# Layer-1 cross-attention scores from f32 keys in two row halves of TensorE

### What does this kernel compute?

```python
h = _layernorm(x, ln2_w, ln2_b)
q = (h @ q_w + q_b).reshape(B, T, H, HD).transpose(0, 2, 1, 3)
k = (enc @ k_w + k_b).reshape(B, S, H, HD).transpose(0, 2, 1, 3)
v = (enc @ v_w + v_b).reshape(B, S, H, HD).transpose(0, 2, 1, 3)
attn = jnp.einsum('bhtd,bhsd->bhts', q, k) * scale
attn = jnp.where(enc_mask[:, None, None, :], neg, attn)
attn = jax.nn.softmax(attn, axis=-1)
ca = jnp.einsum('bhts,bhsd->bhtd', attn, v).transpose(0, 2, 1, 3).reshape(B, T, C)
x = x + ca @ out_w + out_b
```

### What does the change do?

Keys of layer 1 stay f32 (`k_t`), laid out so that rows 0 to 63 hold four heads of a unit and rows 64 to 127 the other four, with a row of ones for the negated maximum and a row for the mask. The scores of two chunks are four f32 matmuls of 64 rows and 224 columns, which alternate between the two row halves and write to two PSUM banks; nothing else is added to them. The folding of queries through the key weights (L998) is gone, as are the splits into rounded and remaining parts of keys and queries. The maxima come from f32r copies of keys and queries (`k_r`, `q_r`), again in row halves by turns. One exponential covers two chunks (896 columns). The value matmuls follow each pair of chunks, two pairs behind. The shift is turned by two matmuls into a row of each query block and added there by VectorE for all 128 rows.

```diff
+        q_rows = q_bd[:, :].rearrange("p (t u h s) -> p t u h s", t=2, u=UNITS, h=TILE_HEADS)
+        q_base, q_full = q_rows[:, 0], q_rows[:, 1]
+        q_r = sb("q_r", [128, UNITS, TILE_HEADS, S], F32R)
+        n4 = sb("n4", [128, 2, 128])
...
-        k_hl = sb("k_hl", [128, UNITS, T], F32R)
...
+        k_t = sb("k_t", [128, UNITS, T])
...
-        qk_hi = sb("qk_hi", [128, UNITS, PAIRS, S], F32R)
-        qk_lo = sb("qk_lo", [128, UNITS, PAIRS, S], F32R)
+        k_r = sb("k_r", [128, UNITS, T], F32R)
...
-                pe.matmul(dst, k_hl[:, u, keys], unit(qk_hi, u, 128), start=True, stop=False)
...
-            krow, q = ((ONE + 1, q_hi), (CA, q_lo))[layer]
-            pe.matmul(ps[0:KP, 2 + g % 3, 0:HS], c_hi[b][0:krow, keys], unit(q, u, krow), start=False, stop=True
+            pe.matmul(ps[0:KP, 2 + g % 3, 0:HS], c_hi[b][0:ONE + 1, keys], unit(q_hi, u, ONE + 1), start=False, stop=True
...
+        def exp_pair_act(act, p):
+            act.wait_ge(*upto("ca1.s", p + 1))
+            if p >= PAIR_DEPTH:
+                act.wait_ge(*upto("ca1.pv", p - PAIR_DEPTH + 1))
+            act.activation(pT_pair[p % PAIR_DEPTH].rearrange("p (j x) -> p j x", j=2),
+                           ps[0:KP, SCORE_BANKS[p % 2]:SCORE_BANKS[p % 2] + 2, 0:HS], ACT.Exp, scale=scale1
+                           ).then_inc(sem("ca1.p"), 1)
...
-        def value_pair_pe(pe, g):
-
-            u, c = g // NC, g % NC
+        def value_pair_pe(pe, n):
+            u, c = 2 * n // NC, 2 * n % NC + 1
...
+                    at = (t // 2 * 2 + (k + 1 - c)) * 2 * QT + t % 2 * QT
                     mm = pe.matmul(ps[TILE_COLS * t:TILE_COLS * (t + 1), 6 + u % 2, 0:QT],
-                                   vals[:, b, k, GROUPS * e + t, :], p[:, t * QT:(t + 1) * QT],
+                                   vals[:, b, k, GROUPS * e + t, :], pT_pair[n % PAIR_DEPTH][:, at:at + QT],
...
+        def cross1_pe(pe):
+            for p in range(NC * UNITS // 2):
+                u, c = 2 * p // NC, 2 * p % NC
+                scores1_pair_pe(pe, p)
+                if p >= 2:
+                    value_pair_pe(pe, p - 2)
+                if u + 1 < UNITS and c == LAST_PAIR:
+                    shift1_pe(pe, u + 1)
+                maxima1_pair_pe(pe, p + 1)
+                if 2 * p == PICKS_AT:
+                    pick_pe(pe, 0, None)
+                if 2 * p == LAST_PICKS_AT:
+                    pick_pe(pe, 1, 0)
+            value_pair_pe(pe, NC * UNITS // 2 - 2)
+            value_pair_pe(pe, NC * UNITS // 2 - 1)
+            keep_clock_pe(pe, 3, 4)
+            pick_pe(pe, 1, 1)
+            project_cross1_pe(pe)
...
+        def cross1_dve(dve):
+            maxima1_pair_dve(dve, 0)
+            for p in range(NC * UNITS // 2):
+                u, c = 2 * p // NC, 2 * p % NC
+                if u + 1 < UNITS and c == LAST_PAIR:
+                    negated1_dve(dve, u + 1)
+                    shift1_dve(dve, u + 1)
+                maxima1_pair_dve(dve, p + 1)
...
+        def query_rows_pool(pool, u):
             e, b = u // B, u % B
             pool.wait_ge(*upto("ca1.qs", e + 1))
-            pool.tensor_tensor(q_m[:, place(u), :, :],
-                               qT[:, 1 + e, b * SLOT:b * SLOT + S].unsqueeze(1).broadcast_to([128, PAIRS, S]),
-                               hmask2[:, :].unsqueeze(2).broadcast_to([128, PAIRS, S]),
-                               ALU.mult).then_inc(sem("ca1.qm"), 1)
-
-        def high_query1_act(act, u):
-            act.wait_ge(*upto("ca1.qm", u + 1))
-            act.copy(unit(qk_hi, u, 128), unit(q_m, u, 128)).then_inc(sem("ca1.qk"), 1)
-
-        def low_query1_pool(pool, u):
-            pool.wait_ge(*upto("ca1.qk", u + 1))
-            pool.wait_ge(*upto("ca1.qm", u + 1))
-            pool.tensor_tensor(unit(qk_lo, u, 128), unit(q_m, u, 128), unit(qk_hi, u, 128).bitcast(F32), ALU.subtract
-                               ).then_inc(sem("ca1.ql"), 1)
-
-        def query_bank(u, lo):
-            return (2, 5 - u)[lo] if u < B else 5
-
-        def context_queries1_pe(pe, u, lo):
-
-            if lo:
-                pe.wait_ge(*upto("ca1.ql", u + 1))
+            pool.tensor_tensor(q_base[:, u, :, :], spread(qT[:, 1 + e, of_tokens(b)]), head_rows(), ALU.mult
+                               ).then_inc(sem("ca1.qb"), 1)
...
+        def rounded_query1_act(act, u):
+            act.wait_ge(*upto("ca1.qb", u + 1))
+            act.copy(q_r[:, u, :, :], q_base[:, u, :, :]).then_inc(sem("ca1.qr"), 1)
+        def row_tile(t, j, u):
+            return t[half(j), u, :, :].rearrange("p h s -> p (h s)")
+        def piece1(i):
+            j, pair, k = i % 2, i // 2 // NB, i // 2 % NB
+            return j, pair, k, 2 * j + pair
+        def maximum1_pe(pe, u, i, bank):
+            j, pair, k, t = piece1(i)
+            pe.matmul(ps[0:QT, bank, 0:BLK], row_tile(q_r, j, u)[:, pair * QT:(pair + 1) * QT],
+                      k_r[half(j), u, k * BLK:(k + 1) * BLK], start=True, stop=True).then_inc(sem("ca1.piece"), 1)
+        def pair1(slot):
+            for i in (2 * slot, 2 * slot + 1):
+                yield 1 + i // MAXIMA, i % MAXIMA
...
+        def maxima1_pair_pe(pe, slot):
+            if slot >= (UNITS - 1) * MAXIMA // 2:
+                return
+            for u, i in pair1(slot):
+                g = pieces(1, u) + i
+                if i == 0:
+                    pe.wait_ge(*upto("ca1.qr", u + 1))
+                    pe.wait_ge(*upto("keys.r", NB * (u + 1)))
+                pe.wait_ge(*upto("ca1.free", g - 1))
+                maximum1_pe(pe, u, i, g % 2)
...
+        def shift1_pe(pe, u):
+            g = pieces(1, u) + MAXIMA
+            pe.wait_ge(*upto("ca1.neg", u + 1))
+            pe.wait_ge(*upto("ca1.free", g - 1))
+            for pair in range(2):
+                mm = pe.matmul(ps[:, g % 2, pair * QT:(pair + 1) * QT], n4[0:QT, pair, :], ident[0:QT, 0:QT],
+                               start=True, stop=True)
+            mm.then_inc(sem("ca1.piece"), 1)
+        def shift1_dve(dve, u):
+            g = pieces(1, u) + MAXIMA
+            dve.wait_ge(*upto("ca1.piece", g + 1))
+            dve.wait_ge(*upto("ca1.qb", u + 1))
+            dve.tensor_tensor(q_full[:, u, :, :].rearrange("p h s -> p (h s)"), ps[:, g % 2, 0:2 * QT],
+                              q_base[:, u, :, :].rearrange("p h s -> p (h s)"), ALU.add).then_inc(sem("ca1.free"), 1)
+        def scores1_pair_pe(pe, p):
+            u, c = 2 * p // NC, 2 * p % NC
+            if c == 0:
+                pe.wait_ge(*upto("keys.f", NB * (u + 1)))
+                pe.wait_ge(*upto("ca1.free", pieces(1, u + 1)))
+            if p < 2:
+                pe.wait_ge(*upto("vals.done", UNITS + 1 + p))
+            else:
+                pe.wait_ge(*upto("ca1.p", p - 1))
+            for k in range(2):
+                keys = slice((c + k) * KP, (c + k + 1) * KP)
+                for j in range(2):
+                    mm = pe.matmul(ps[0:KP, SCORE_BANKS[p % 2] + j, k * 2 * QT:(k + 1) * 2 * QT],
+                                   k_t[half(j), u, keys], row_tile(q_full, j, u), start=True, stop=True)
+            mm.then_inc(sem("ca1.s"), 1)
...
             pe.wait_ge(*upto("vals.done", 3))
             for k in range(MAXIMA // 2):
                 if k == 1:
                     pe.wait_ge(*upto("ca1.qs", 2))
                     pe.wait_ge(*upto("keys.f", 10))
-                first_maxima_pe(pe, 1, k)
+                first_pair1_pe(pe, k)
                 if k == 0:
                     keys_pe(pe, 11)
                 elif k == 1:
                     pe.wait_ge(*upto("keys.f", 11))
                     values_chunk_pe(pe, 4, (0, 1))
                 elif k == 2:
+                    values_chunk_pe(pe, 4, (2, 3))
+                elif k == 3:
                     pe.wait_ge(*upto("keys.f", 12))
-                    context_queries1_pe(pe, 0, 1)
-                    values_chunk_pe(pe, 4, (2,))
-                elif k == 3:
-                    context_queries1_pe(pe, 1, 0)
-                    values_chunk_pe(pe, 4, (3,))
-                    pe.wait_ge(*upto("vals.done", 4))
-                    context_queries1_pe(pe, 1, 1)
+                    values_chunk_pe(pe, 5, (0, 1))
                 elif k == 4:
-                    first_scores_pe(pe, 1, 0)
-                    pe.wait_ge(*upto("ca1.qlo", 1))
-                    values_chunk_pe(pe, 5, (0,))
+                    values_chunk_pe(pe, 5, (2, 3))
                 else:
-                    values_chunk_pe(pe, 5, (1,))
-                    for c in range(1, AHEAD):
-                        first_scores_pe(pe, 1, c)
-            values_chunk_pe(pe, 5, (2, 3))
-            shift_pe(pe, 1, 0)
-            keep_clock_pe(pe, 7, PAIR_CLOCK)
+                    keep_clock_pe(pe, 2, 3 * PAIR_CLOCK)
+            shift1_pe(pe, 0)
+            maxima1_pair_pe(pe, 0)
...
-            act.copy(k_hl[:, u, at], ps[:, KEY_BANKS[i], 0:BLK]).then_inc(sem("keys.hi"), 1)
```

(150 more changed lines are left out.)

159 lines of the change are left out of this document (63 added, 96 removed).

### What did one profiled run look like?

How to read it: one execution, slowest core, us unless ns; L and a number is a source line. 1 busy time by engine, 2 the same in 40 slices (tenths; PEclk the granted TensorE clock), 3 DMA queues, 4 the chain that set the end, 5 groups by cost and what they waited for, 6 DMA issues and landing times.

```text
span 212.9 us, 3822 instructions; the slowest of 8 cores (210.0 to 212.9 us)
## 1 busy us (share of the span) xinstructions
PE 196.2 (92%) x1488; PEld 158.6 (74%) x1488; DVE 117.0 (55%) x216; ACT 133.1 (63%) x254; POOL 75.0 (35%) x83
## 2 busy tenths in 40 slices
PE   0298979899999999999999999999989999999995
PEld 0295968678788888878887894798857766777694
DVE  4027866977866565743233347645877476670031
ACT  6226546578688776677994793866556556456522
POOL 7501037994423314241452463348960000000010
PEclk9999999999999999999999999999999999999999
DMA  5899890000000000000000000000000000000000
GB/s 89 285 302 330 150 312 30 3 3 2 0 3 0 0 0 0 3 0 0 0 5 0 0 0 3 0 0 3 2 0 3 0 3 0 3 0 5 0 0 15
DMA packets 3458, 8.27 MB, mean 39 GB/s; under 512 B 784, under 2 KB 1408, under 8 KB 3440
## 3 DMA queue, kind: packets, MB, share of 16 engines
q1 hardware_dynamic: 3152, 7.94, 12.9%
q10 hardware_dynamic: 288, 0.08, 0.2%
HBM read 7.96 MB, written 0.07 MB: 38 GB/s over the span
## 4 chain that ended last, share of the span: by engine, by line
PE 80%; DVE 11%; DMA 4%; ACT 2%; issue 1%; POOL 0%; ACTq 0%; DVEq 0%; POOLq 0%
PE ps L613 8%; PE ps L517 7%; PE ps L670 5%; PE ps L606 5%; PE ps L603 4%; PE ps L651 4%; PE ps L653 4%; PE ps L604 4%; PE ps L652 4%; DMA cols<-in_cols 4%; DVE pmax L544 3%; PE ps L345 3%; DVE pmax L537 3%; PE ps L1093 2%; PE ps L1092 2%; PE ps L289 2%
## 5 line engine op out<-in xcount | busy, mean ns | idle before, releaser
L623 ACT ACTIVATE pT<-ps 125x448 f32<-125x448 f32 x80 | 42.8, 544 | 25.5 <-PE ps L613 23.7
L544 DVE TENSOR_REDUCE pmax<-ps 112x1 f32<-112x500 f32 (+1 forms) x66 | 43.1, 677 | 20.5 <-PE ps L517 20.5
L631 POOL TENSOR_TENSOR p_lo<-pT,p_hi 125x448 fp32r<-125x448 f32 x20 | 23.8, 1192 | 41.1 <-ACT p_hi L627 41.1
L627 ACT CAST p_hi<-pT 125x448 fp32r<-125x448 f32 x48 | 27.3, 568 | 1.4
L517 PE MATMUL ps<-c_hi,q_hi 99*112 99x500 f32 (+1 forms) x66 | 26.2, 402 | 1.0
L316 POOL TENSOR_TENSOR rstd<-var,neg_half 128x1 f32<-128x1 f32 x6 | 3.3, 558 | 66.1 <-DVE var L298 66.0
L631 DVE TENSOR_TENSOR p_lo<-pT,p_hi 125x448 fp32r<-125x448 f32 x28 | 18.2, 651 | 12.3 <-ACT p_hi L627 12.0
L606 PE MATMUL ps<-qk_hi,k_hl 128*125 128x448 f32 x48 | 19.0, 399 | 0.0
L603 PE MATMUL ps<-q_lo,c_hi 96*125 96x448 f32 x48 | 18.2, 380 | 0.0
L613 PE MATMUL ps<-q_lo,c_hi 99*125 99x448 f32 x48 | 17.9, 372 | 0.4 <-ACT q_lo L592 0.3
L651 PE MATMUL ps<-p_hi,cv_hi 125*97 125x448 f32 x48 | 17.7, 369 | 0.0
(11 more groups left out here) (188 smaller groups left out, 396.0 us busy)
## 6 DMA issues: line engine op xcount, KB each, us to landing
ctxa<-in_ctx SPq DMA_DIRECT2D x2, 594.0 KB, 11.8
full<-in_full SPq DMA_DIRECT2D x1, 622.0 KB, 13.3
sa_wq<-in_sa_wq SPq DMA_DIRECT2D x1, 512.0 KB, 7.3
sa_wk<-in_sa_wk SPq DMA_DIRECT2D x1, 512.0 KB, 8.1
sa_wv<-in_sa_wv SPq DMA_DIRECT2D x1, 512.0 KB, 9.4
sa_wo<-in_sa_wo SPq DMA_DIRECT2D x1, 512.0 KB, 10.5
ca_wq<-in_ca_wq SPq DMA_DIRECT2D x1, 512.0 KB, 14.2
ca_wo<-in_ca_wo SPq DMA_DIRECT2D x1, 512.0 KB, 18.4
```

Source lines behind the costliest of these rows:

```text
L544: dve.tensor_reduce(pmax[0:w, u % B, t, i % NB:i % NB + 1], ps[0:w, g % 2, 0:BLK], AX.X, ALU.max).then_inc(sem(n + ".free"), 1)
L623: act.activation(pT[g % (DEPTH, PAIR_DEPTH)[layer]][:, :], ps[0:KP, 2 + g % 3, 0:HS], ACT.Exp, scale=scale).then_inc(sem(n + ".p"), 1)
L627: act.copy(p_hi[g % DEPTH][:, :], pT[g % DEPTH][:, :]).then_inc(sem("ca0.ph"), 1)
L631: eng.tensor_tensor(p_lo[g % DEPTH][:, :], pT[g % DEPTH][:, :], p_hi[g % DEPTH][:, :].bitcast(F32), ALU.subtract).then_inc(sem("ca0" + sig ...
```

### What were the times without the change?

| what | value |
|---|---|
| time, median of 3 | 213.81 us (213.55 to 214.29) |
| the profiled execution | 214.7 us; span of its slowest core 212.9 us |
| busy in the span: TensorE, VectorE, ScalarE, GpSimd | 196.2, 117.0, 133.1, 75.0 us |
| share of the chain that ended last: TensorE, VectorE | 80%, 11% |
| granted clock of TensorE | 9 or more tenths in each of 40 slices |

### What was predicted before the run?

TensorE was taken to set the pace (busy 12.03 of 12.30 us in unit 1). Some 3 us over the loop, 1.5 ahead and a few tenths from key copies made about 5 us less: 208.8 us, range 204.5 to 215.

### Did it help?

New time over old: 0.9971, so close to no change.

The changed kernel takes 213.29 us (median of 20), the kernel before 214.02 us in the same series; the ratio is 0.9971 (0.996 to 0.9981). By the ratio that is 0.6 us off, where 5 were forecast and 204.5 to 215 us given as the range: a gain clear of the noise, but an eighth of the forecast.

The account below looks back on a forecast made before the run.

Parts of the forecast that it names:

- Row halves overlap, and the scores gain nothing: Scores of a chunk pair: four f32 matmuls take 0.77 us with row halves at once, against 0.82, gaining almost nothing.
- Even maxima shorten the units that take them: Units with maxima: two maxima per pair keep VectorE evenly supplied; 1.75 us per pair, 11.7 us against 12.30.
- The last unit, "about 9 us against 10.60": Unit without maxima: about 9 us against 10.60, counted in the some 3 us gained over the loop.
- The stretch ahead of the loop, 1.5 us less: Ahead of the loop: four L998 and their splits go, the first maxima start sooner; 1.5 us less.
- Lighter key copies, a few tenths: Key copies on ScalarE: lighter ones give a few tenths of a us more.
- The way to slower: Scores: f32 row halves don't overlap, 0.7 us more per pair, 17 us over 24 pairs, about 222 us; slower 0.19.

### Why was the prediction wrong?

A unit is half of the heads of one batch, worked through in six pairs of key chunks; in all units but the last the maxima of the next unit are found too. The forecast was 5 us less: some 3 over the four units, 1.5 ahead of them, a few tenths from lighter copies. Measured were 0.6 us.

**The main cause.** The change left the work that paces the kernel, TensorE's columns, about as long as it was, so only what stands between could gain. The three units that take maxima became 2.09 us shorter, and two places gave 1.52 back, in both of which TensorE changes more often between row halves, value tiles and full rows: 0.86 us in the last unit, 0.66 ahead of the loop. The rest is the 0.57 us that was measured. With the value matmuls of the last unit put back into bursts of two pairs (and a fourth buffer for exponentials, which that needs), that unit took 9.80 us instead of 10.92, and the kernel 212.55 us, 0.9914 of the kernel before instead of 0.9971. That burst was the largest single loss. Ahead of the loop only 0.36 us was shown in the same way; that the changes make the rest of it is argued from the rows.

**Row halves overlap, and the scores gain nothing: right.** The prediction asked for 0.77 us for four f32 matmuls of 64 rows if the halves run at once; the trace shows 0.76 us behind maxima and 0.95 behind values, against 0.82 and 1.01 for four full-row f32r matmuls before. A plain f32 column takes about four times as long as an f32r one (128 columns in 0.22 us against 500 in 0.23), there are half as many of them, and two run at once, which leaves the same time. With the same matmuls in f32r the scores of a pair took 0.41 us and the stretch from the queries to the last values 50.3 us instead of 58.1 on a core at full clock: the columns are what paces this loop. The Trainium skill, TensorEngine Tiling (Array Packing), Key Properties, says that different tiles can load weights and multiply in parallel; the trace agrees, with the 0.76 us.

**Even maxima shorten the units that take them: right in kind, about half in size.** The forecast was 11.7 us for such a unit, 0.6 less than before, 1.8 over three. Two took 11.94 and 11.91 us, with steps of 1.69 and 1.82 us by turns for a pair where 1.75 was estimated. But the 2.09 us hold two things that are not the rhythm: 0.82 us on the first unit's chain were four foldings of queries, which are gone, and 0.38 us in the third were the picking of the first heads, which the change moved into the last unit. That leaves about 0.9 us. That the even order matters is shown from the other side: with values in bursts of two pairs everywhere, which brings the maxima of two pairs together, a unit with maxima took 12.32 us.

**The last unit, "about 9 us against 10.60": wrong, the step that failed most.** The prediction itself priced the value bursts that come twice as often, at two changes more for four chunks and 0.2 us each, which is 1.2 us in a unit; it held that the scores gain nothing, and the last unit has no maxima whose rhythm could gain. By these terms the unit gets longer, yet the sum let it gain 1.6 us. It took 10.92 us, where it had taken 10.06 from its first shifted score. The bursts cost 1.12 us of it by the run with bursts of two. A pair took 1.41 us before and takes 1.48 now: 0.52 us of values for one pair against 0.90 for two, and 0.95 us of scores behind them where 0.76 would do. Six pairs of 1.5 us are the forecast 9 us, but the unit also holds the picking of heads, 0.56 and 0.35 us, of which the 0.56 stood in the unit before (as 0.38), and the wait at its end: the larger exponential, 0.92 us for two chunks against 0.54 for one, makes it 1.58 us from the last score to the last value instead of 1.25.

**The stretch ahead of the loop, 1.5 us less: wrong, 0.66 us more.** The folding of queries went, and VectorE's first reduction did start 0.42 us sooner after the query matmuls. But the sum had no term for how fast the six reductions then follow. Before, they ran nearly without a pause, so that work taken off TensorE there could gain little; after the change TensorE paces them, with a step of 1.48 us where a reduction needs 1.20. Each lump of value matmuls between two pairs of maxima now brings a change from row halves to full rows and one back, seen as 0.41 us for a matmul of 0.22. The reductions took 8.42 us instead of 7.34. With one half of a value block moved behind the last maxima they took 8.06 us. The Trainium skill, TensorEngine Tiling (Array Packing), Key Properties, says that a change of tiling mode drains TensorE; the trace agrees in that a change costs time, 0.19 us in this row, and doesn't show what the time goes into.

**Lighter key copies, a few tenths: wrong, nothing.** From the self-attention's query and key matmuls to the cross-attention's query matmuls it is 13.95 us before and 13.94 after; ScalarE and GpSimd do less there, but TensorE sets the pace. **The way to slower** didn't come: it needed row halves that run one after the other. Its 222 us is not the sum of its own terms either: 17 us on top of 208.8 would be about 226.

### What carries over to other kernels?

Two schedules are compared like for like, from one piece of work to the same piece, tails and side work included, and with an eye on work that moved from one stretch to another; a row-time multiplied by a count is not the length of a stretch. When a cost has been priced, carry it into every stretch that pays it. Count the changes of tiling as work, and choose the size of a burst by stage: small bursts where another engine needs an even supply, large ones where none does. Before you take filling away from a wait, look at whether the filling holds the clock.

### What did the hardware show unexpectedly?

With one block of value matmuls moved away from VectorE's reductions (and twelve idle matmuls left out), TensorE was busy 0.73 of 2.00 us there and stood still for 1.38; behind it the granted clock of one core was 0.50 (1.2 GHz) for some 9 us, while another core with the same instructions, busy 0.75 of 2.00 us at the same place, stayed at 1.00. From the query matmuls to the last values the core that lost the clock took 61.34 us instead of 57.75, and since the slowest core counts, an edit that saved 0.4 us on most cores gave 217.19 us, 1.2% more than the kernel before. With only half of the block moved TensorE stood still for 0.28 us there on the core that was read, and every core of the profiled execution kept the clock. Scores in f32r saved 7.8 us on a core at full clock and nothing in the time.

A change of tiling cost 0.14 to 0.19 us: 0.41 against 0.22 us for the first full-row matmul behind row halves, 0.95 against 0.76 for scores in row halves behind value tiles, and 2 x 0.52 against 0.90 for values in two bursts instead of one.
